# From an expert stage to an attention stage: where the next weights are split, and on which queues the first transfers go

**Trace summary.** One profiled execution on the slowest core, in us unless ns is written; L12 is line 12 of the kernel. 1 busy time (PEld: TensorE's weight loads), 2 busy tenths in 40 slices (PEclk: granted clock), 3 DMA queues, 4 the chain that ended last, 5 costly groups with the idle time before them and its releaser, 6 DMA issues.

```text
span 1748.9 us, 47889 instructions
## 1 busy us (share of the span) xinstructions
PE 1565.2 (89%) x15349; PEld 1483.3 (85%) x15350; DVE 1309.5 (75%) x2748; ACT 960.8 (55%) x1780; POOL 899.7 (51%) x794
## 2 busy tenths in 40 slices
PE   2899999999993699999999999999999999677896
PEld 1889988988892599999999999999999998567795
DVE  5888888888884577878787777778787875388865
ACT  1555455455542456565666666665656665255564
POOL 0554655555553656565656556565656562044433
PEclk9999999999996799999999999999999999799998
DMA  7321221222115424243433434343424330133321
GB/s 212 129 91 51 91 91 43 95 91 92 40 46 125 87 51 87 58 90 60 87 66 80 72 72 76 67 83 61 90 58 89 65 64 13 43 97 97 88 66 42
DMA packets 234887, 135.90 MB, mean 78 GB/s; under 512 B 155727, under 2 KB 223081, under 8 KB 234345
## 3 DMA queue, kind: packets, MB, share of 16 engines
q1 hardware_dynamic: 234857, 135.53, 33.8%
HBM read 106.64 MB, written 28.84 MB: 77 GB/s over the span
## 4 chain that ended last, share of the span: by engine, by line
PE 67%; DVE 14%; issue 9%; ACT 2%; POOL 2%; DMA 2%; SPq 1%; DVEq 1%; ACTq 0%; POOLq 0%
PE ps L354 19%; PE ps L356 16%; PE ps L355 16%; PE ps L774 5%; PE ps L645 4%; DVE ht_h L1572 3%; PE ps L748 2%; PE ps L762 2%; DVE hid_h L1360 2%; DVE ht_l L1355 1%; DVE hid_l L1355 1%; DVE stats L1368 1%; PE ps L828 1%; PE ps L688 1%; POOL rstd L1897 1%
## 5 line engine op out<-in xcount | busy, mean ns | idle before, releaser
L1355 DVE TENSOR_TENSOR hid_l<-hid,hid_h 128x512 fp32r<-128x512 f32 x319 | 251.9, 791 | 130.4 <-ACT hid_h L1089 90.5
L354 PE MATMUL ps<-xh,wc_hi 128*128 128x256 f32 x720 | 217.3, 302 | 42.3 <-DVE xl L1355 25.1
L354 PE MATMUL ps<-wc_hi,hid_h 128*128 128x256 f32 (+1 forms) x680 | 198.7, 292 | 13.7 <-DVE hid_l L1355 13.7
L356 PE MATMUL ps<-xh,wc_lo 128*128 128x256 f32 x720 | 208.4, 290 | 0.0
L355 PE MATMUL ps<-xl,wc_hi 128*128 128x256 f32 x720 | 208.2, 289 | 0.0
L354 PEld LDWEIGHTS ps<-xh,wc_hi 128*128 128x128 f32 x720 | 141.9, 197 | 66.3 <-DVE xl L1355 25.8
L1744 POOL TENSOR_TENSOR rstd<-vare,minus_half 128x2 f32<-128x2 f32 x99 | 72.3, 730 | 241.8 <-DVE vare L1377 241.8
L355 PE MATMUL ps<-wc_lo,hid_h 128*128 128x256 f32 (+1 forms) x680 | 192.4, 283 | 0.0
L356 PE MATMUL ps<-wc_hi,hid_l 128*128 128x256 f32 (+1 forms) x680 | 192.3, 283 | 0.0
L1847 POOL TENSOR_TENSOR stage<-stage,amax 128x1024 f32<-128x1024 f32 x64 | 122.1, 1908 | 115.8 <-DVE amax L1534 115.8
L1825 POOL TENSOR_TENSOR stage<-stage,maskf 128x1024 f32<-128x1024 f32 x64 | 164.8, 2596 | 3.4 <-DMA stage<-fside_Bx16xSxS 3.4
(11 more groups left out here) (274 smaller groups left out, 5110.9 us busy)
## 6 DMA issues: line engine op xcount, KB each, us to landing
stage<-fside_Bx16xSxS SPq DMA_DIRECT2D x128, 256.0 KB, 5.1
ada<-emb_dram SPq DMA_DIRECT2D x128, 128.0 KB, 2.9
xin<-x SPq DMA_DIRECT2D x144, 64.0 KB, 2.1
l_out<-yout SPq DMA_DIRECT2D x35, 256.0 KB, 2.3
shared<-l_out SPq DMA_DIRECT2D x35, 256.0 KB, 2.7
out<-stage SPq DMA_DIRECT2D x140, 64.0 KB, 2.0
stage<-L_cond_Wi SPq DMA_DIRECT2D x8, 1024.0 KB, 5.1
stage<-L_cond_Wo SPq DMA_DIRECT2D x8, 1024.0 KB, 7.6
```

The lines of the kernel that those rows point to most:

```text
L354: pe.matmul(o, lhs[0], rhs[0], start=first, stop=False)
L356: return pe.matmul(o, lhs[1], rhs[0], start=False, stop=last)
L1355: return dve.tensor_tensor(out_t, whole, high.bitcast(F32), ALU.subtract)
```

**Old kernel.**

- time, median of 3 runs: 1751.94 us (1743.86 to 1752.13)
- profiled execution: 1750.68 us, span 1748.9 us
- mean granted TensorE clock: 0.963
- TensorE busy, share of the span: 89%
- VectorE, ScalarE, GpSimd busy: 75%, 55%, 51%
- TensorE busy in 20 us from 520, 540, 560, 580, 600, 620 us: 9.66, 8.88, 6.17, 14.87, 17.70, 17.86 us
- granted clock there: 0.73, 0.51, 0.74, 0.76, 0.81, 0.91
- TensorE busy in 700 to 1000 us: 296.08 us at 1.00
- stores from `yout` (256 KB), issue to landing: 2.3 us, median of 35

**Computes.**

```python
x = L0(x, itok_B_0_7)      # expert FFN 256 -> 1024 -> 256 (8 experts, one per sample), residual, layer norm
x = L1(x, mask, timestep, attention_bias)
#   emb = silu(sin_emb(timestep)) @ W_ada + b_ada; scale, shift = split(emb)
#   x = ln(x) * (1 + scale) + shift
#   x = x + softmax(q k^T / 4 + attention_bias, masked) v @ Wo + bo        # 16 heads of 16
#   x = x + gelu2(ln(x) * g2 + beta2 @ W1 + b1) @ W2 + b2                  # 256 -> 1024 -> 256
x = L2(x, safety_score)
#   U_o, V_o = gram_schmidt(U), gram_schmidt(V); basis = U_o @ V_o.T
#   x + strength * (x @ basis @ basis.T[:, :R] @ resp_w.T + resp_b + safety_bias)
x = L3(x, itok_B_0_2)      # one of three MLPs by class (w1_nr w2_nr | w1_tsr w2_tsr | w1_sr w2_sr w3_sr), residual, layer norm
```

**Change tried.** The raw loads of C's weights are gone. The 4608 columns are cut into 32 slices of 144; in B's step i SyncE loads slice i into a small buffer `wc_in`, ScalarE copies it to `wc_hi` in the same step, and VectorE subtracts in step i+1. ScalarE issues the first load of ada ahead of A's last store, then half of the first x loads (SyncE issues the other half) and the first bias load. GpSimd's last square root of Gram-Schmidt goes between two steps of A's last layer norm. VectorE's wait for the last store becomes a wait for the tile to be written (`a_y`), and the low part of `m` is made after B's first statistics.

```diff
-RAW = WC_COLS // 3
+SLICE = WC_COLS // NQ
+        wc_in = sb("wc_in", [P, SLICE])
...
-        raw_cols = [slice(n * RAW, (n + 1) * RAW) for n in range(3)]
-        raws = [hid_flat[:, 0:RAW], stage[:, 1, 0:RAW], hid_flat[:, 0:RAW]]
...
+        def load_quad(eng, src, of, sem_in, at=0):
+            for j, n in enumerate(src, at):
+                eng.dma_start(xin[(j % 2) * S:(j % 2 + 1) * S, j // 2, :],
+                              of[bass.ds(n, 1)].rearrange("a s d -> (a s) d")).then_inc(sem_in, 16)
...
 SyncE:
-            sp.wait_ge(s["a_w_lo"], 2 * E)
-            sp.wait_ge(s["a_w_last"], 2 * E)
-            def load_raw(n):
-                sp.dma_start(raws[n], inp["wc"][:, n * RAW:(n + 1) * RAW]).then_inc(s["raw_in"], 16)
-            load_raw(1)
-            sp.wait_ge(s["a_split"], apart(sp, n_a * (FC // 2)))
-            load_raw(0)
             a_store(n_a)
-            first = slots(slot_i, 0, 0, A_SLOTS - 1)
+            first = slots(sp, slot_i, 0, 0, A_SLOTS - 1, 2)
             sp.wait_ge(s["a_out"], apart(sp, (n_a + 1) * 16))
+            sp.wait_ge(s["a_x_in"], apart(sp, (n_a + 2) * (16 * QS)))
+            load_quad(sp, [n + QS for n in first], l0_out, s["b_x_in"])
             sp.wait_ge(s["emb_out"], 16)
...
+            def b_load_w(i):
+                sp.wait_ge(s["c_w_lo"], i if isinstance(i, int) else apart(sp, i))
+                sp.dma_start(wc_in[:, :], inp["wc"][:, bass.ds(i * SLICE, SLICE)]).then_inc(s["c_w_in"], 16)
...
             def b_step(i):
-                if among(i, 1):
-                    if not isinstance(i, int) or i >= 0:
-                        sp.wait_ge(s["b_added"], 2 * i + 2)
-                    b_load_bias(i + 1)
+                if among(i, 1) and (not isinstance(i, int) or i >= 0):
+                    sp.wait_ge(s["b_added"], 2 * i + 2)
+                    load_bias(sp, i + 1)
                 if among(i, 2):
-                    src = slots(slot_i, 0, (i + 2) * QS, A_SLOTS - 1)
+                    src = slots(sp, slot_i, 0, (i + 2) * QS, A_SLOTS - 1)
                     b_load_x(i + 2, src)
+                if among(i, 0):
+                    b_load_w(i)
                 if among(i, 2):
                     b_load_ada(i + 2)
...
-            b_load_x(0, first)
-            b_load_ada(0)
             b_step(-1)
-            sp.wait_ge(s["raw_lo"], 1)
-            load_raw(2)
             b_step(0)
 TensorE:
-            for i in range(-1, 3):
+            b_step(-1)
+            pe.wait_ge(s["m_ready"], 1)
+            for i in range(0, 3):
                 b_step(i)
...
-            pe.wait_ge(s["raw_lo"], 3)
+            pe.wait_ge(s["c_w_lo"], NQ)
 ScalarE:
             normalise_out("a", n_a, n_a * 16)
+            act.wait_ge(s["b_w_lo"], n_a)
+            act.wait_ge(s["b_w_in"], n_a * 16 + 16)
+            act.wait_ge(s["emb_out"], 16)
+            load_ada(act, 0)
+            first = slots(act, slot_i, 0, 2, A_SLOTS - 1, 2)
+            act.wait_ge(s["a_out"], (n_a + 1) * 16)
+            act.wait_ge(s["a_x_in"], n_a * (16 * QS) + 2 * (16 * QS))
+            load_quad(act, [n + QS for n in first], l0_out, s["b_x_in"], 2)
+            act.wait_ge(s["a_w_lo"], 2 * E)
+            load_bias(act, 0)
             act.wait_ge(s["m_ps"], 3)
             act.activation(m_hi[:, :, :], bank(3, "p (c n) -> p c n", c=KC), ACT.Copy).then_inc(s["m_hi_ready"], 1)
-            def raw_high(n):
-                act.wait_ge(s["raw_in"], 16 * max(n + 1, 2))
-                act.activation(wc_hi[:, raw_cols[n]], raws[n], ACT.Copy).then_inc(s["raw_hi"], 1)
-            act.wait_ge(s["a_out"], (n_a + 1) * 16)
+            def b_act_w(i):
+                act.wait_ge(s["c_w_in"], i * 16 + 16)
+                act.activation(wc_hi[:, bass.ds(i * SLICE, SLICE)], wc_in[:, :], ACT.Copy).then_inc(s["c_w_hi"], 1)
...
                 if among(i, 1):
                     b_act_q(i + 1, 0)
                 if among(i, 0):
+                    b_act_w(i)
                     b_act_ctx(i)
...
-            b_step(-1)
-            raw_high(0)
-            raw_high(1)
-            b_step(0)
-            raw_high(2)
-            for i in range(1, 3):
+            for i in range(-1, 3):
                 b_step(i)
 VectorE:
-            dve.wait_ge(s["m_hi_ready"], 1)
-            dve.tensor_tensor(m_lo[:, :, :], ps[:, 3, :].rearrange("p (c n) -> p c n", c=KC),
-                              m_hi[:, :, :].bitcast(F32), ALU.subtract).then_inc(s["m_ready"], 1)
-            def raw_low(n):
-                dve.wait_ge(s["raw_hi"], n + 1)
-                low(wc_lo[:, raw_cols[n]], raws[n], wc_hi[:, raw_cols[n]]).then_inc(s["raw_lo"], 1)
-            dve.wait_ge(s["a_out"], (n_a + 1) * 16)
+            def b_weight_low(i):
+                dve.wait_ge(s["c_w_hi"], i + 1)
+                v = bass.ds(i * SLICE, SLICE)
+                low(wc_lo[:, v], wc_in[:, :], wc_hi[:, v]).then_inc(s["c_w_lo"], 1)
+            dve.wait_ge(s["a_y"], n_a + 1)
             dve.memset(vflat, 0.0).then_inc(s["vblk_zero"], 1)
...
                 if among(i, 1):
                     b_ln1(i + 1)
                 if among(i, -1):
+                    b_weight_low(i - 1)
                     b_ffn(i - 1, 0)
...
             b_step(-2)
-            b_step(-1)
-            raw_low(0)
-            raw_low(1)
-            dve.wait_ge(s["raw_lo"], 2)
-            b_step(0)
-            raw_low(2)
-            for i in range(1, 3):
+            dve.wait_ge(s["m_hi_ready"], 1)
+            dve.tensor_tensor(m_lo[:, :, :], ps[:, 3, :].rearrange("p (c n) -> p c n", c=KC),
+                              m_hi[:, :, :].bitcast(F32), ALU.subtract).then_inc(s["m_ready"], 1)
+            for i in range(-1, 3):
                 b_step(i)
 GpSimd:
-            a_finish(n_a)
-            pool.wait_ge(s["gs_dot"], n_a + 1)
-            pool.tensor_tensor(gs[:, 2:3], gs[:, 0:1], half[0:2 * R, :], ALU.pow).then_inc(s["gs_norm"], 1)
+            def gs_last():
+                pool.wait_ge(s["gs_dot"], n_a + 1)
+                pool.tensor_tensor(gs[:, 2:3], gs[:, 0:1], half[0:2 * R, :], ALU.pow).then_inc(s["gs_norm"], 1)
+            a_finish(n_a, gs_last)
```

More of the change, by code:

```diff
@@ L323, in build @@
             a_w_in a_w_hi a_w_lo a_x_in a_xT a_xh a_xl a_xb a_fc1 a_gelu a_hi a_split a_fc2 a_res a_stat a_var
-            a_rstd a_shift a_norm a_gain a_y a_out blank_xb blank_ps raw_in raw_hi raw_lo c_filled b_w_in b_w_hi b_w_lo a_w_last a_w_mid
+            a_rstd a_shift a_norm a_gain a_y a_out blank_xb blank_ps c_w_in c_w_hi c_w_lo c_filled b_w_in b_w_hi b_w_lo a_w_last a_w_mid
             b_x_in b_ada_in b_bias_in b_bias b_mask b_stat b_var b_rstd b_norm b_scaled b_xm b_xb b_xT b_xh b_xl
@@ L335, in build @@
         block = ctx.enter_context(nc.Block())
-        hid_flat = hid[:, :, :].rearrange("p f t -> p (f t)")
         def among(i, o):
             return not isinstance(i, int) or 0 <= i + o < NQ
-        raw_cols = [slice(n * RAW, (n + 1) * RAW) for n in range(3)]
-        raws = [hid_flat[:, 0:RAW], stage[:, 1, 0:RAW], hid_flat[:, 0:RAW]]
         def apart(eng, value):
@@ L367, in w_piece, with slots, load_bias, load_ada @@
             return hi[v], lo[v], staged[v]
+        def slots(eng, table, which, first, limit, count=QS):
+            return [eng.value_load(table[0:1, which, bass.ds(first + j, 1)], min_val=0, max_val=limit)
+                    for j in range(count)]
+        def load_quad(eng, src, of, sem_in, at=0):
+            for j, n in enumerate(src, at):
+                eng.dma_start(xin[(j % 2) * S:(j % 2 + 1) * S, j // 2, :],
+                              of[bass.ds(n, 1)].rearrange("a s d -> (a s) d")).then_inc(sem_in, 16)
+        def load_bias(eng, i):
+            for p in range(PAIRS):
+                for b2 in range(2):
+                    eng.dma_start(bias[b2 * S:(b2 + 1) * S, p, :].rearrange("q (h k) -> q h k", h=NH),
+                                  inp["fside_Bx16xSxS_0"][bass.ds(i * QS + 2 * p + b2, 1)]
+                                  .rearrange("a h q k -> q (a h) k")).then_inc(s["b_bias_in"], 16)
+        def load_ada(eng, i):
+            for p in range(PAIRS):
+                for b2 in range(2):
+                    eng.dma_start(ada[b2 * S:(b2 + 1) * S, p, :],
+                                  emb_dram[bass.ds(i * QS + 2 * p + b2, 1), :].to_broadcast([S, 2 * D]))\
+                        .then_inc(s["b_ada_in"], 16)
         def bounds(eng, which, e):
@@ L412, in _ @@
                 sp.dma_start(erows[:, n, :, :], inp["erows_packed"][n].partition_broadcast(P)).then_inc(s["rows_in"], 16)
[L413 to L421, removed]
             def store_quad(dst, src, to, sem_out):
@@ L428, in a_next @@
             def a_next(g):
-                src = slots(src_i, 0, g * QS + QS, B - 1)
+                src = slots(sp, src_i, 0, g * QS + QS, B - 1)
                 sp.wait_ge(s["a_xT"], g + 1)
                 sp.wait_ge(s["a_xb"], g + 1)
-                load_quad(src, x_rows, s["a_x_in"])
```

(27 more changed lines are left out.)

**Effect.** Change in run time: -0.82%.

| | before | changed |
|---|---|---|
| time, median of 5 runs | 1750.51 us (1743.86 to 1752.13) | 1735.49 us (1733.28 to 1736.10) |
| ratio | | 0.9918 (95%: 0.9899 to 0.9937) |
| span of the profiled execution | 1748.9 us | 1734.3 us |

A forecast was written before the change was run, and what follows sets the result against it. TensorE bounds the middle stage, a chain of latencies the transition into it. About 5 us up to the transposes, 3 at step 0 and 1 to 1.5 at step 1 make about 9.5 us off: 1742.0 us, range 1734 to 1748.

The forecast's parts named there:

- The sum: Transition from stage A to stage B: about 9.5 us off the path; TensorE's clock may shift it a few us either way.
- The store would leave 1.1 us earlier and land in about 3 us: Last store of stage A, without two weight loads ahead: leaves about 1.1 us earlier, lands in about 3 for 6.36; 3.4 saved.
- The gain of the head: End of stage A to stage B's first transposes: store 3.4 us, queues 1.2, up to 0.5 given back; about 5 us.
- Two queues save 1.2 us: Start of stage B: two of the four x issues move to ScalarE's queue, 1.2 us saved, and ada is there before.
- The end of Gram-Schmidt moves ahead and does not bind: End of stage A: Gram-Schmidt's end moves ahead of the last store and so should not bind; no us charged.
- The late split of `m` gives 0.5 us back: Start of stage B: the late split of `m` and the bias issues on ScalarE may give 0.5 us back.
- The first two splits cost 3 us ahead of step 0's first addition of scores and bias, the third 1 to 1.5 ahead of step 1's: Stage B, raw-weight splits: about 3 us goes ahead of step 0's addition, 1 to 1.5 us ahead of step 1's.
- A slice costs nothing in a settled step: Settled steps of stage B: load, copy and subtraction fit gaps of 2.7 us on VectorE and 1.4 on ScalarE; charged nothing.
- the way to a slower kernel: Stage B: slices land late, ScalarE's copy holds the context path 0.5 us in each of 32 steps, 1758 us; slower 0.08.

**Why the prediction was right, and where its sizes were off.**

The forecast was 1742 us, and faster by over 0.5%; the change gave a ratio of 0.9918 (0.9899 to 0.9937), 1735.49 us, near the lower end of the stated range of 1734 to 1748. The direction and the mechanism held. The sum was too small: 9.5 us were forecast and 14.4 measured, between 11 and 18. In the two profiled executions the transition from stage A to stage B became 11.25 us shorter.

**The main cause is the raw weights' way into stage B**: their loads ahead of the last store and their splits in steps 0 and 1. With the slices undone and every other part of the change kept, the kernel took 1746.42 us, 0.9991 (0.9978 to 1.0004) of the time before: no gain was left that can be measured. With the slices alone on the kernel before, the ratio was 0.9944 (0.9926 to 0.9962), a gain of 9.8 us. The two halves were priced by adding each back to the changed kernel: the two loads of 768 KB alone gave 0.9952, 6.0 us dearer than the change, the split work alone 0.9958, 7.0 us dearer, each open by about 4 us either way. Together they make 13 us, and undoing the slices as a whole cost 12.8 (0.0073 x 1750.51).

The other parts pay only beside the slices. The slices alone took 1737.99 us; with the second queue, the later low part of `m` and the new wait of the zeroing added, and only Gram-Schmidt's root left behind the layer norm, it was 1733.67 us in the same round of runs.

The steps of the prediction, one by one:

- *The store would leave 1.1 us earlier and land in about 3 us.* It left 1.0 us earlier (7.57 for 8.55 us after stage A's last addition) and landed in 2.24. With the two loads put back it took 7.80 us to land. The gain of the head, from stage A's last addition to stage B's first transposes, was put at 5 us and was 6.24; 0.76 of the missing 1.24 is the store's landing, which was expected to be slowed by ada's first load and was not.
- *Two queues save 1.2 us.* With all first loads on one queue the transposes came 1.5 us later, but the ratio was 0.9915 for 0.9918: nothing that can be measured. The Trainium skill, "DMA: Bandwidth & Descriptors", section "Issuing engines are not separate DMA queues", says that issuing from several engines saves only the issuing engine's time, since the transfers run on the same 16 DMA engines. The trace agrees: what the second queue saved is issue time, 1.5 us at the transposes, while the store landed in 2.1 us with one queue and in 2.24 with two.
- *The end of Gram-Schmidt moves ahead and does not bind.* With the root put behind the layer norm again the transposes came 1.86 us later, and the ratio was 0.9922. With the slices alone, in the old order, the chain of Gram-Schmidt and `m` held VectorE to 19.15 us after stage A's last addition, and the earlier x was of no use. So the reordering lets the freed store pay in the head: with only the root left behind, VectorE started the first statistics 15.65 us after that addition, since its wait of 2.79 us for the high part of `m` and its subtraction of 0.69 us no longer stood ahead of them. The later low part and the new wait of the zeroing were not tried alone.
- *The late split of `m` gives 0.5 us back.* From B's first statistics to the normalisation it was 2.62 us for 2.22: 0.4, about as forecast.
- *The first two splits cost 3 us ahead of step 0's first addition of scores and bias, the third 1 to 1.5 ahead of step 1's.* This is the term that came out furthest above its forecast of 4 to 4.5 us, though the ratio alone doesn't put it clear of that. From before to after, the stretch ahead of step 0's addition became 3.55 us shorter and steps 0 to 2 another 1.46. Added back alone the splits cost 2.42 us at step 0's addition, 5.26 at step 3's, and 7.0 by the ratio. What the forecast left out is that the cost goes on behind the splits: with them added, steps 0, 1 and 2 lasted 0.87, 0.63 and 1.34 us longer. From before to after, step 0 did not become shorter (28.44 and 28.53 us), but there the clock differed too: in the changed kernel it stood at 0.50 to 0.52 from 560 to 580 us, in step 0 of the kernel before it was 0.82 in one window of 5 us (575 to 580). The difference came in step 2, 29.28 us before and 27.91 after, and the granted clock differs there. TensorE in the window from 630 to 635 us of the kernel before (window, length, busy us of PE, PEld, DVE, ACT, POOL, granted clock, DMA share, GB/s):

```profile
630.00:635.00 5.00, 3.49 (x17) 3.52 (x18) 3.55 (x5) 3.90 (x5) 4.29 (x4) 0.66 1.27 181
```

  A third of full speed was missing there. All three kernels that split in steps 0 and 1 (the one before, the changed one with the slices undone, the changed one with the split work added) show such a window at 0.66 in step 2, and step 2 lasted 29.25 to 29.28 us in them; in the five without, the clock stood at 1.00 there and step 2 lasted 27.90 to 27.94. That the splits bring the longer step 2 is shown by adding them; that they do it through the clock is argued from these windows.
- *A slice costs nothing in a settled step.* Steps 3 to 31 did not get longer (28.27 us for 28.32). The slice lands 1.9 us after its issue (median), and neither its copy (0.32 us) nor its subtraction (0.30 us) is on the chain. So the way to a slower kernel, ScalarE waiting for each slice, did not come about: ScalarE starts its copy straight behind the step's query projection. The 0.05 us by which a step is shorter is not the slices' either, since the changed kernel with the slices undone shows 28.27 too.

Of the span's 14.6 us, 11.25 lie in the transition. The rest is not shown to come from the change. The 0.5 in stage A is within the scatter of the eight profiles (its last addition came between 525.07 and 526.01 us). The 1.4 in the settled steps stays with the slices undone. From step 31's addition to stage C it took 71.71 us before and 70.06 with the change, but 67.4 to 68.1 in all six kernels of the experiments, with the slices or without.

**What to carry to other kernels.**

A prefetch that is issued ahead of a store on the critical path can be paid by that store: here two loads of 768 KB took its landing from 2.24 to 6.36 us or more. One-off work of several us at the start of a pipelined stage can be cut into as many slices as there are steps, and laid into gaps that the settled step shows in the trace: here that work cost nothing measurable there. Where several chains end at the same point, undo the parts one at a time and also try the main part alone: the second queue and the moved root each shortened the head by 1.5 to 1.9 us and each, undone alone, changed no time, yet the main part without any of the others was 4.3 us slower than with most of them.

**What the runs showed of the hardware.**

- What a saved us was worth went also with TensorE's granted clock. In step 0 of the changed kernel it stood at 0.50 and 0.52 (0.50 is the lower level, 1.2 GHz) from 570 to 580 us with TensorE busy throughout; in the profiled execution of the changed kernel with two loads of 768 KB added ahead of the store it was at 1.00 (2.4 GHz) from 575 us on, and step 0 lasted 24.16 us for 28.53. That kernel's runs scattered from 1734 to 1743 us. The Trainium skill, "TensorE: Matmul & The Clock Gate", section "What's actually happening", says that the throttled state is the default and that activity releases it; the trace of the changed kernel agrees as far as that the clock stood at 0.50 from 530 to 550 us, where TensorE was busy 9.8 of 20 us at the change of stages. Why it came back so much earlier in one of the two is open; the kernel with the loads also gives TensorE one stretch of that step's work in one piece of 3.65 us instead of two.
- GpSimd's square root of two columns took 2.13 us instead of 0.70 in the kernel before, while VectorE made the third split beside it, a subtraction of 1536 columns from 594.42 us on for 1.75 us. The GpSimd row:

```profile
594.60 2.13 POOL L1744 TENSOR_TENSOR rstd<-vare,minus_half 128x2 f32<-128x2 f32 x1 [6.58 <-DVE vare L1377]
```

  In the changed kernel, which has no such split, the same instruction took 0.69 us. In the two other kernels with a third split (the changed one with the slices undone, and the one with the split work added) it took 2.13 us again.
